# A mixture-of-experts kernel on one core: token loads queued ahead of an operand store, the second tile's scaling moved to its unit's end, and preparation moved within the first units

**Profiler page.** How to read it: one execution, slowest core, us unless ns; L and a number is a source line. 1 busy time by engine, 2 the same in 40 slices (tenths; PEclk the granted TensorE clock), 3 DMA queues, 4 the chain that set the end, 5 groups by cost and what they waited for, 6 DMA issues and landing times.

```text
span 2199.2 us, 27465 instructions
## 1 busy us (share of the span) xinstructions
PE 2173.5 (99%) x9528; PEld 1789.7 (81%) x9528; DVE 1442.0 (66%) x2358; ACT 1185.4 (54%) x2190; POOL 0.2 (0%) x4
## 2 busy tenths in 40 slices
PE   9989999999999999999999999999999999999998
PEld 6778888888888888888888888888888888888887
DVE  8767656666666656665766666665676666665555
ACT  6555555555555555555555555555555455555454
POOL 0000000000000000000000000000000000000000
PEclk9999999999999999999999999999999999999999
DMA  5344743465335733474445624473247434572200
GB/s 213 137 167 167 302 173 153 174 253 227 150 147 187 294 131 115 170 266 188 170 174 216 264 117 176 158 286 161 107 181 270 192 152 181 200 273 95 98 29 39
DMA packets 65643, 393.20 MB, mean 179 GB/s; under 512 B 7456, under 2 KB 7456, under 8 KB 52640
## 3 DMA queue, kind: packets, MB, share of 16 engines
q1 hardware_dynamic: 65360, 390.92, 46.5%
q10 hardware_dynamic: 144, 0.52, 0.1%
HBM read 263.49 MB, written 130.02 MB: 179 GB/s over the span
## 4 chain that ended last, share of the span: by engine, by line
PE 93%; DVE 4%; DMA 1%; issue 1%; ACT 1%; SPq 0%; DVEq 0%; ACTq 0%
PE gu_ps L310 20%; PE gu_ps L311 20%; PE gu_ps L312 20%; PE down_ps L319 11%; PE down_ps L320 11%; PE down_ps L321 11%; DVE work L550 1%; DMA stage<-w 1%; DVE out_acc L559 1%; DMA xop<-x_copy 0%; DVE split L474 0%; SPq L205 0%; DVE h L622 0%; DVE h L620 0%; DVE u L614 0%
## 5 line engine op out<-in xcount | busy, mean ns | idle before, releaser
L310 PE MATMUL gu_ps<-xop,w_hi 128*128 128x512 f32 x2016 | 787.8, 391 | 13.9 <-DVE u L601 10.5
L312 PE MATMUL gu_ps<-xop,w_hi 128*128 128x512 f32 x2016 | 785.4, 390 | 0.0
L311 PE MATMUL gu_ps<-xop,w_lo 128*128 128x512 f32 x2016 | 785.3, 390 | 0.0
L601 DVE TENSOR_TENSOR u<-p_sb,gu_ps 128x512 f32<-128x512 f32 x288 | 197.9, 687 | 662.6 <-PE gu_ps L312 662.3
L467 ACT ACTIVATE h<-gu_ps 128x512 f32<-128x512 f32 x288 | 172.3, 598 | 557.4 <-PE gu_ps L312 557.4
L310 PEld LDWEIGHTS gu_ps<-xop,w_hi 128*128 128x128 f32 x2016 | 378.8, 188 | 101.0 <-DVE u L601 13.5
L319 PE MATMUL down_ps<-h_hi,w_hi 128*128 128x512 f32 x1152 | 449.4, 390 | 3.7 <-DVE work L550 3.7
L320 PE MATMUL down_ps<-h_hi,w_lo 128*128 128x512 f32 x1152 | 448.5, 389 | 0.0
L321 PE MATMUL down_ps<-h_lo,w_hi 128*128 128x512 f32 x1152 | 448.3, 389 | 0.0
L312 PEld LDWEIGHTS gu_ps<-xop,w_hi 128*128 128x128 f32 x2016 | 378.9, 188 | 79.2
L311 PEld LDWEIGHTS gu_ps<-xop,w_lo 128*128 128x128 f32 x2016 | 379.0, 188 | 77.4
(11 more groups left out here) (32 smaller groups left out, 690.6 us busy)
## 6 DMA issues: line engine op xcount, KB each, us to landing
xop<-x_scratch SPq DMA_DIRECT2D x32, 3584.0 KB, 12.9
w_scratch<-split SPq DMA_DIRECT2D x128, 576.0 KB, 3.1
w_hi<-w_scratch SPq DMA_DIRECT2D x64, 576.0 KB, 4.9
w_lo<-w_scratch SPq DMA_DIRECT2D x64, 576.0 KB, 6.0
acc_scratch<-out_acc SPq DMA_DIRECT2D x32, 1024.0 KB, 4.6
out_acc<-acc_scratch SPq DMA_DIRECT2D x32, 1024.0 KB
stage<-w SPq DMA_DIRECT2D x72, 384.0 KB, 5.6
x_scratch<-xop SPq DMA_DIRECT2D x4, 3584.0 KB, 11.0
```

The source lines that it names most:

```text
L310: nc.tensor.matmul(out, w_hi[:, s, c], xop[:, x, b, 0], start=first, stop=False, skip_group_check=True)
L311: nc.tensor.matmul(out, w_lo[:, s, c], xop[:, x, b, 0], start=False, stop=False, skip_group_check=True)
L312: return nc.tensor.matmul(out, w_hi[:, s, c], xop[:, x, b, 1], start=False, stop=True, skip_group_check=True)
L601: nc.vector.tensor_tensor(u2[:, n % 2], p7_sb[:], gu_ps[:, BY, :], ALU.add).then_inc(u2_done, 1)
```

**Starting point.**

| what | value |
|---|---|
| time, median of 3 runs | 2201.82 us (2201.17 to 2202.57) |
| profiled execution: its time, its span | 2201.03 us, 2199.2 us |
| TensorE busy, share of the span | 2173.5 us, 99% |
| VectorE busy, share of the span | 1442.0 us, 66% |
| ScalarE busy, share of the span | 1185.4 us, 54% |
| one undisturbed unit, from u (L601) at 428.25 us to u at 435.74 us | 7.49 us |
| u (L601) of unit 8, and of unit 57 | 76.10 us, 458.18 us |
| VectorE waits for the token loads (`xop<-x_copy`), first 260 us | 14.6 us in 2 waits |
| matmuls in the stretch 20 to 40 us, and in 60 to 80 us | 80, 88 |

**Computes.**

```python
def ref(h, gating_probs, shared_gate_prob, Wg, Wu, Wd, Sg, Su, Sd):     # h: 64 x 64 x 256
    g = jnp.einsum('bsd,edf->ebsf', h, Wg)
    u = jnp.einsum('bsd,edf->ebsf', h, Wu)
    expert_outs = jnp.einsum('ebsf,efd->ebsd', jax.nn.silu(g) * u, Wd)
    expert_output = jnp.einsum('be,ebsd->bsd', gating_probs, expert_outs)
    shared = jnp.einsum('bsf,fd->bsd', jax.nn.silu(h @ Sg) * (h @ Su), Sd)
    sg = shared_gate_prob[:, :, None]
    return (1.0 - sg) * expert_output + sg * shared
x = x + ref(x, fside, condB[:, None], Wg, Wu, Wd, Sg, Su, Sd)
```

**Change tried.** The loads of raw tokens are issued at the first unit of a group, and the store of the operands two units later, where before the store went first. The sum T3 is made one unit later, and in the first group the steps are spread over other units. `hi_sums(1)` goes behind the first Silu, the coefficients go one unit later. For the second tile of a group, scale moves from the start of VectorE's next unit to the end of the unit in which the first tile is added, and its addition follows there; both now stand ahead of the weight preparation of that unit (`lo_sums`, `lo_raws`).

```diff
-        HI_ORDER = (T3, T1, T2, B11, T4, B21, B22)
-        LO_ORDER = (T3, T1, T2, T4, B11, B21, B22)
-        SUM_STEPS = (((T3, T1), (), (), (), (T2,), (T4,), (), ()), ((T3,), (), (), (T1,), (T2,), (T4,), (), ()))
-        HI_STEPS = (((), (T3,), (T1,), (), (), (T2, B11), (T4, B21), (B22,)),
-                    ((), (T3,), (), (), (T1,), (T2, B11), (T4, B21), (B22,)))
-        LO_STEPS = (((), (), (T3,), (T1,), (), (), (T2, T4, B11), (B21, B22)),
+        SUM_STEPS = (((), (), (T3,), (T1,), (), (T2,), (T4,), ()), ((), (T3,), (), (T1,), (T2,), (T4,), (), ()))
+        HI_STEPS = (((), (), (), (T3,), (T1,), (B11,), (T2, B21, B22), (T4,)),
+                    ((), (), (T3,), (), (T1,), (T2, B11), (T4, B21), (B22,)))
+        LO_STEPS = (((), (), (), (), (T3,), (T1,), (T2, B11, B21), (T4, B22)),
                     ((), (), (), (T3,), (T1,), (T2,), (T4, B11), (B21, B22)))
...
-                if 1 <= g < NP and f == 0:
+                if 1 <= g < NP - 1 and f == 0:
+                    load_whole(g + 1)
+                if 1 <= g < NP and f == 2:
                     store_x(g)
-                    if g + 1 < NP:
-                        load_whole(g + 1)
...
                     if n == 0:
                         hi_raws(1)
-                        hi_sums(1)
...
                     nc.scalar.activation(h1[:, n % 2], gu_ps[:, BX, :], ACT.Silu).then_inc(s1_done, 1)
+                    if n == 0:
+                        hi_sums(1)
...
-            for n in range(NU + LAG + 2):
+            for n in range(NU + LAG):
...
-                if n >= 3 and (n - 3) % NF == NF - 1:
-                    scale(1, n - 3)
...
                 if n >= 2 and (n - 2) % NF == NF - 1:
                     accumulate(0, n - 2)
-                if n >= 3 and (n - 3) % NF == NF - 1:
-                    accumulate(1, n - 3)
+                    scale(1, n - 2)
+                    accumulate(1, n - 2)
                 if ("lo", n) in prepared:
                     lo_sums(prepared["lo", n])
                     lo_raws(prepared["lo", n])
-                if n == NF - 2:
+                if n == NF - 1:
                     coefficients()
```

More of the change, by code:

```diff
@@ L170, in hi_count @@
         def hi_count(g, o):
-            return NX * g + (HI_ORDER if g else HI_FIRST).index(o) + 1
+            order = sum(HI_STEPS[g > 1], ()) if g else HI_FIRST
+            return NX * g + order.index(o) + 1
         def lo_count(g, o):
-            return NX * g + (LO_ORDER if g else LO_FIRST).index(o) + 1
+            order = sum(LO_STEPS[g > 1], ()) if g else LO_FIRST
+            return NX * g + order.index(o) + 1
         def prep_units(k):
@@ L269, in _ @@
                 if n == 2:
-                    for g in range(2, NP):
-                        for t in range(2):
-                            sp.dma_start(x_copy[g - 2, t], x_dram[2 * g + t]).then_inc(tokens_copied, 16)
-                if 1 <= g < NP and f == 0:
+                    for j in range(2 * (NP - 2)):
+                        sp.dma_start(x_copy[j // 2, j % 2], x_dram[j + 4]).then_inc(tokens_copied, 16)
+                if 1 <= g < NP - 1 and f == 0:
+                    load_whole(g + 1)
+                if 1 <= g < NP and f == 2:
                     store_x(g)
-                    if g + 1 < NP:
-                        load_whole(g + 1)
                 if ("sum", n + 1) in prepared:
```

**Estimate beforehand.** TensorE, busy 99% of the span, was taken to bound the kernel, so only its waits count. The terms summed as 2201.8 - 13 - 2 + 12 + 1 = 2199.8, forecast 2200 us, range 2191 to 2207.

**Effect.** About level: a run takes 0.19% more time than it did.

| what | before | after |
|---|---|---|
| time, median of 12 runs each | 2201.89 us (2200.88 to 2203.68) | 2205.89 us (2205.45 to 2207.37) |
| profiled execution: its time, its span | 2201.03 us, 2199.2 us | 2205.54 us, 2203.8 us |
| u of unit 8, of unit 25, of unit 287 | 76.10, 217.99, 2184.33 us | 74.94, 205.11, 2188.85 us |

The changed kernel is slower: the ratio of the times is 1.0019, with a 95% interval of 1.0012 to 1.0027. The last row, the start of VectorE's operation u in three units of the profiled execution, tells more than the total. By unit 25 the changed kernel is 12.9 us ahead; between unit 25 and unit 287 it loses 17.4 us. So there are two stories, and the second is longer.

What follows compares the result with a forecast made beforehand.

Steps and rivals of the forecast that it cites:

- Token loads: Units 8 to 57: TensorE's waits for u, late through token loads queued behind the operand store, go; 13 us removed.
- Lighter first units: First units, 80 matmuls between 20 and 40 us: lighter work there should give back 2 us.
- The new wait: Group's end meeting weight-slot preparation, once in eight passes: u later, wait 2.2 us instead of 0.7, 12 us added.
- T3 behind the additions in two units: In two units T3 stands behind the same additions, which adds about 1 us.
- The half clock: After the eight waits of 2.2 us the granted clock falls, another 1 us each; toward about 2211 us; slower 0.17.
- the likeliest case: Whole kernel: about 2200 us; chance of a time within 0.2% 0.46.
- Other group ends: Group ends other than the eight meetings: 0.1 us lost at each, named only on the way to about 2211 us.

**Why the prediction was right in its mechanisms and wrong in its direction.**

The main cause of the measured outcome: the change puts the second tile's addition, with its scale, ahead of the weight preparation and of u, in the unit where VectorE already had the least room; TensorE's last product of the unit waits for u. Once in each of eight passes the end of a group meets the preparation of a weight slot there: u comes 1.5 us later, TensorE stands for 2.0 us, and three of these waits are followed by a stretch at half clock. From unit 25 to unit 287 the kernel takes 1983.74 us instead of 1966.34, 17.4 us more; with the second tile's scale and addition put back it takes 1966.34 us again, and the whole kernel 2187.11 us, where the kernel before took 2202.64 us beside it. With the addition alone put back it takes 1967.95 us, so the addition carries nearly all of the loss. This outweighs the gain of 12.9 us that the rest of the change brings by unit 25.

Point by point, in the order of the forecast sum (2201.8 - 13 - 2 + 12 + 1 = 2199.8 us):

- *Token loads, 13 us removed.* Right. With scale and addition put back, the distance from unit 8 to unit 25 falls from 141.89 to 128.88 us, 13.0 us. The queue order alone brings 12.6 of them (129.25 us), so the later T3 was not needed for it. The loss of 15.6 us between units 8 and 57, of which the 13 was taken, is 15.1 us by the figures given for it (458.18 - 76.10 - 49 x 7.49); the 13 does not hang on that.
- *Lighter first units, 2 us.* Too much: u of unit 8 starts at 74.94 us instead of 76.10, 1.2 us earlier. Unit 1 gains 1.2 us (7.22 us from u to u, 8.41 before), but the deferred steps and coefficients make units 7 and 8 later: 8.46 and 7.78 us, 7.95 and 7.50 before. Part of the work was moved from one crowded unit to another. One pair of executions gives the 1.2 us; of the experiments' kernels the two with the old first units have u of unit 8 at 75.86 and 75.92 us, the two with the new ones at 75.14 and 75.11, so 0.9 us in the mean of all six.
- *The new wait, 1.5 us more in eight passes, 12 us.* Right: 1.46 us each, 11.7 us. That u would move by about 1.45 us was read from four start times in the trace of the kernel before; it moved by 1.47 us.
- *T3 behind the additions in two units, 1 us.* Right: from unit 8 to 25 the changed kernel takes 1.3 us more than with scale and addition put back (130.17 against 128.88 us).
- *The half clock, left out of the sum.* This is the step that failed. The forecast counted the waits of about 2 us at their own length, and named a fall of the clock behind them only as the way to a slower time, at 1 us for each of the eight. It happened behind three, and each cost 1.6 us (8.1 us to the next u instead of 6.5): 4.8 us. By these numbers the two kernels would lie within 1 us of each other without them. The rows gave a hint: the kernel before showed granted clocks of 0.91 and 0.85 in the two 20 us stretches of its long waits (3.3 and 5.7 us), and 1.00 around its waits of 0.5 us; 2 us lay between, and the likeliest case was set as if nothing would follow.
- *Other group ends.* The forecast sum left them out, and its sentence on a slower outcome put 0.1 us on each. The 24 of them between units 25 and 287 lose 0.02 to 0.05 us each, 0.84 us together: u starts about 1 us later there, just as TensorE comes to need it. This is about what is left of the 17.4 us: 17.4 - 11.7 - 4.8 = 0.9 us.

With the measured sizes the sum is -13.0 - 1.2 + 11.7 + 1.3 + 4.8 + 0.9 = +4.5 us, which is what u of the last unit shows (2188.85 against 2184.33 us) and close to the difference of the medians, 4.0 us. The forecast of 2 us faster was a small difference of large terms; with the first units at the 1.2 us measured and the 4.8 us of half clock in it, it would have come to 2201.8 - 13 - 1.2 + 12 + 1 + 4.8 = 2205.4 us.

What was only argued: the twelve times of the changed kernel fall into two groups, near 2205.6 and near 2207.3 us. The distance of 1.7 us is about that of one more half-clock stretch, but only one execution was profiled. The times of the other kernels point the same way: the three whose profile shows no half clock between start and end scatter by 0.1 to 0.2 us over four runs each, while the changed kernel, the one before and the one with scale and addition alone moved scatter by 1.5 to 2.8 us.

**What to carry to other kernels.**

When work is moved on an engine that is not the bottleneck, look at the unit where most of its work meets, not at its busy share (66% here): add up the start times from the last result that the bottleneck took to the next one it needs, and compare with the room there. An early end that nobody waits for, as the second addition's, is worth nothing, while the 1.3 us it took ahead of u cost 8 x 1.3 us and the half clock behind it. A small load that somebody needs soon goes ahead of a large store on the same queue that nobody waits for: issued behind the store the loads landed after 11.4 us, ahead of it after 3.4 us, and that one change of order, alone, was worth 0.63% of the time. And a change of several parts is to be taken apart: by u of the last unit this one held a gain of about 14 us (2184.33 to 2170.36 us with scale and addition put back) and a loss of about 18.5 us (2170.36 to 2188.85 us).

**What the runs showed of the hardware that was not expected.**

A wait of TensorE of 2.0 us may or may not be followed by half clock: in each of two kernels with eight such waits, three were followed by it and five were not, and not the same ones. Each such stretch cost 1.6 us. None of the eight waits of 0.7 us, and none of those of 0.5 us, was followed by one, nor was a wait of 1.4 us at 24 us, which three of the kernels have. The kernel before has one wait of 3.3 and one of 5.7 us, and half clock came with both. What decides between the waits of equal length was not tried.

A short wait also costs a little more than itself. After the wait of 1.99 us at 456.4 us the clock stayed at 1.00, but the first matmul was recorded with 0.50 us instead of 0.39, and the second started 0.33 us after it, where 0.227 us is usual; behind the other four waits of the changed kernel without half clock it is 0.33 to 0.34 us.
